# Layer 1: the low half of the turned values is made before the rotary products of the third query head

### What does this kernel compute?

```python
xq = (x @ wq).reshape(bsz, seq_len, 32, 128)
xk = (x @ wk).reshape(bsz, seq_len, 8, 128)
xv = (x @ wv).reshape(bsz, seq_len, 8, 128)
xq = _apply_rope(xq, cos, sin)      # out_r = xr*c - xi*s; out_i = xr*s + xi*c
xk = _apply_rope(xk, cos, sin)
keys, values = jnp.repeat(xk, 4, axis=2), jnp.repeat(xv, 4, axis=2)
scores = einsum('bhqd,bhkd->bhqk', q, k) / sqrt(128) + causal_mask
attn = softmax(scores)
out = einsum('bhqk,bhkd->bhqd', attn, v)
return out.reshape(bsz, seq_len, 32 * 128) @ wo
...
x = x + s * silu(ffn(xn))
```

### What does the change do?

In the slots `p` = 0 VectorE makes the low half of the turned values (`values_lo`) before the rotary products of query head 2 (`rope(order[1])`) and not after them. Nothing else moves; the work is the same.

```diff
@@ -1633,8 +1633,8 @@
                 normalise(s, 0)
                 normalise(s, 1)
                 if p == 0:
+                    values_lo(J)
                     rope(order[1])
-                    values_lo(J)
                     turned_lo(s, 0)
                     turned_lo(s, 1)
                     rope(order[2])
```

### Where does the old version spend its time?

The page is one execution under the profiler, slowest core; times in us unless marked ns, Lnnn a source line. Parts: engine busy times, 40 slices in busy tenths (PEclk is TensorE's granted clock), DMA queues, the critical chain, the costliest instruction groups (busy, mean ns, idle before and its releaser), DMA issues.

```text
span 1215.0 us, 19756 instructions
## 1 busy us (share of the span) xinstructions
PE 1126.3 (93%) x6680; PEld 922.1 (76%) x6680; DVE 856.0 (70%) x2383; ACT 562.9 (46%) x1413; POOL 579.9 (48%) x433
## 2 busy tenths in 40 slices
PE   7997899998999999269999999999999999999998
PEld 5785677876877877147788888788888888888886
DVE  7976676666667675666777677767676767676777
ACT  4435545454455452215544545445535454454343
POOL 5766755353546330444734543626436336355241
PEclk9999899999999999679999999999999999999999
DMA  7266554635444320530110300201102002011021
GB/s 261 86 197 194 166 174 118 186 88 139 144 135 139 106 70 1 207 128 18 53 36 1 87 1 19 70 1 53 35 1 81 8 18 70 2 44 44 1 88 70
DMA packets 47587, 101.37 MB, mean 83 GB/s; under 512 B 6016, under 2 KB 14848, under 8 KB 47488
## 3 DMA queue, kind: packets, MB, share of 16 engines
q1 hardware_dynamic: 47488, 100.11, 27.2%
HBM read 85.40 MB, written 14.68 MB: 82 GB/s over the span
## 4 chain that ended last, share of the span: by engine, by line
PE 33%; DVE 9%; ACT 6%; POOL 4%; issue 3%; DMA 2%; SPq 0%; DVEq 0%; ACTq 0%; POOLq 0%
PE c_gp L144 8%; PE c_gp L146 7%; PE c_gp L145 7%; ACT c_pr L1443 5%; DVE c_cross L1539 3%; PE c_gp L1383 3%; POOL c_w_l L1681 3%; PE c_s_ps L1356 2%; PE c_t_ps L1373 2%; DMA c_w_raw<-in_w 1%; DVE c_p_l L1578 1%; PE c_gp L1387 1%; DVE c_pr L1571 1%; POOL c_q_rot L1691 1%; DVE c_q_rot L1546 1%
## 5 line engine op out<-in xcount | busy, mean ns | idle before, releaser
L144 PE MATMUL c_gp<-xnT_h,c_w_h 128*128 128x512 f32 x384 | 156.1, 406 | 9.3 <-POOL c_w_l L1681 9.3
L146 PE MATMUL c_gp<-xnT_h,c_w_l 128*128 128x512 f32 x384 | 153.1, 399 | 0.0
L145 PE MATMUL c_gp<-xnT_l,c_w_h 128*128 128x512 f32 x384 | 153.0, 398 | 0.0
L1681 POOL TENSOR_TENSOR c_w_l<-c_w_raw,c_w_h 128x512 fp32r<-128x512 f32 x80 | 104.1, 1307 | 70.4 <-ACT c_w_h L1418 70.4
L1443 ACT ACTIVATE c_pr<-c_pr,c_negm 128x128 f32<-128x128 f32 (+1 forms) x256 | 113.0, 443 | 40.6 <-DVE c_negm L1561 40.5
L741 ACT ACTIVATE a_pr<-a_pr,a_negm 128x128 f32<-128x128 f32 (+1 forms) x256 | 98.9, 449 | 57.3 <-DVE a_negm L874 57.3
L1691 POOL TENSOR_TENSOR c_q_rot<-c_q_rot,c_cross 128x512 f32<-128x512 f32 x64 | 82.8, 1293 | 83.6 <-DVE c_q_rot L1546 83.5
L880 DVE TENSOR_TENSOR a_pT_l<-a_t_ps,a_pT_h 128x384 f16<-128x384 f32 x128 | 71.1, 555 | 60.9 <-ACT a_pT_h L747 58.5
L1539 DVE TENSOR_TENSOR c_cross<-c_gp,c_sin 64x512 f32<-64x512 f32 x160 | 110.2, 689 | 3.6
L144 PE MATMUL c_gp<-c_w_h,c_oT_h 128*128 128x512 f32 x256 | 105.1, 410 | 8.3 <-DVE c_v_l L1550 8.1
L1561 DVE CUSTOM_DVE_ANT_0 c_pr<-c_s_ps,c_causal 128x128 f32<-128x128 f32 (+1 forms) x256 | 73.8, 353 | 40.2 <-PE c_s_ps L1356 40.0
(11 more groups left out here) (175 smaller groups left out, 3116.2 us busy)
## 6 DMA issues: line engine op xcount, KB each, us to landing
c_w_raw<-in_w SPq DMA_DIRECT2D x80, 256.0 KB, 2.6
a_qT<-qs SPq DMA_DIRECT2D x64, 128.0 KB, 3.7
a_kT<-qs SPq DMA_DIRECT2D x64, 128.0 KB, 3.8
a_raw_z<-in_gu_z SPq DMA_DIRECT2D x14, 512.0 KB, 4.9
a_raw_w<-in_gu_w SPq DMA_DIRECT2D x14, 512.0 KB, 3.6
a_raw_s<-in_gu_s SPq DMA_DIRECT2D x14, 512.0 KB, 4.3
qs<-a_qs_h SPq DMA_DIRECT2D x16, 256.0 KB, 2.5
qs<-a_qs_l SPq DMA_DIRECT2D x16, 256.0 KB, 2.3
```

The costliest lines, as they stand in the source:

```text
L144: pe.matmul(out, lh, rh, start=(k == ks[0]), stop=False)
L145: pe.matmul(out, lh, rl, start=False, stop=False)
L146: last = pe.matmul(out, ll, rh, start=False, stop=(k == ks[-1]))
L1681: pool.tensor_tensor(w_l[:, u, :], w_raw[:, n % RAW, :], w_h[:, u, :].bitcast(F32), ALU.subtract).then_inc(w_lo, 1)
```

### What were the times without the change?

| what | value |
|---|---|
| time, median of 3 runs | 1214.88 us (1213.05 to 1216.36) |
| the profiled execution's own time | 1217.24 us |
| its span | 1215.0 us |
| TensorE matmuls busy | 1126.3 us (93%) |
| VectorE busy | 856.0 us (70%) |
| ScalarE busy | 562.9 us (46%) |
| GpSimd busy | 579.9 us (48%) |
| mean granted TensorE clock | 0.977 of full speed |

### What was expected?

TensorE was taken to bound even passes from J = 2, splits and weight loads odd passes 3 to 13, VectorE J = 0. Gains 1.9 + 1.3 + 0.6 = 3.8 us, less a little, gave 1211.5 us, 8 in 10 between 1208.0 and 1214.5.

### What happened to the run time?

About level: a run takes 0.34% less time than it did.

| what | before | after |
|---|---|---|
| time, median of 20 runs each | 1215.53 us (1213.05 to 1217.70) | 1211.68 us (1208.86 to 1214.19) |
| ratio, 95% interval | | 0.9966 (0.9959 to 0.9974) |
| the profiled execution's own time | 1217.24 us | 1212.86 us |
| its span | 1215.0 us | 1210.6 us |
| TensorE, VectorE, ScalarE, GpSimd busy | 1126.3, 856.0, 562.9, 579.9 us | 1124.4, 855.6, 562.9, 579.7 us |

The account below looks back on a forecast made before the run.

Parts of the forecast that it names:

- What goes away: Layer 1, slots p = 0: readout ends about 2 us earlier, so TensorE's 15 waits, 8 plainly of 1.0 us, go away.
- What it is worth in the even passes: Seven even passes from J = 2: TensorE sets the time; first matmul 0.51 to 0.24 us, 0.27 us each, 1.9 us.
- What it is worth in the last pass: J = 15, no new weights to split: the chain runs through the readout, the whole 1.0 + 0.27 us is gained.
- The passes that split weights: Odd passes 3 to 13: chain through GpSimd's splits and weight loads; TensorE's 1 us turns into a later wait.
- Pass 0: J = 0: bound by VectorE, whose sum does not change, so no gain.
- The step that failed: pass 1: J = 1, slot p = 0: may give about half of the gain of J = 15, 0.6 us in the sum.
- The price: Slots p = 0: rotary product of head 2 comes 0.61 us later; its takers have room, head 3 is unmoved.
- The way to the slower side: Later head 2 delays GpSimd and ScalarE 0.6 us, 3.6 us in six odd passes: about 1217 us; slower 0.05.
- The sum: All passes of layer 1: 1.9 + 1.3 + 0.6 = 3.8 us gained, less a little that later slots take back.

### Why was the prediction right, and where it missed?

The main cause of the gain is that TensorE gets the PSUM bank of the turned values before it wants it. In layer 1's slots p = 0 the first output tile takes this bank over, and VectorE read it out only after the three rotary operations of query head 2. With the old order and the bank freed early (VectorE reading its operand from SBUF) the kernel took 1210.20 us against 1215.64; with the new order and the bank kept until the rotary products were done it took 1214.59 us. Of the gain, 3.30 us are seen in eight slots p = 0, the seven even passes from J = 2 and the last (a slot's length is taken from VectorE's first reciprocal in it to the first in the next).

- **What goes away.** The forecast was that all the waits at the first output tile vanish. They did: before, TensorE's weight load ahead of that tile's first matmul (PEld in the rows) waited 15 times, 11.8 us in all, and after it no longer waited. The 8 in which the matmul itself waited as well, 8.1 us, are the odd passes (0.65 us in pass 1, 1.07 us in the others).
- **What it is worth in the even passes.** The forecast was 0.27 us in each of the seven from J = 2, 1.9 us, because there the chain runs through TensorE and the first matmul took 0.51 us of it in place of the 0.24 us of the next matmul. The slots became 0.26 to 0.30 us shorter, 1.96 us together. What was removed is a wait that the matmuls' rows do not show: in each of these slots only TensorE's weight load waited, 0.25 or 0.26 us. In pass 10 before:

```profile
966.02 0.19 PEld L144 LDWEIGHTS c_gp<-c_w_h,c_oT_h 128*128 128x128 f32 x1 [0.25 <-DVE c_v_l L1550]
```

- **What it is worth in the last pass.** Pass 15 has no new weights to split. The forecast was 1.3 us, and the slot became 1.34 us shorter; TensorE's weight load had waited 1.31 us.
- **The passes that split weights.** The forecast was that TensorE's 1 us in passes 3 to 13 turns into a later wait. With the change made only in passes 1 and 3 to 13 the kernel took 1215.49 us against 1215.64, though 7.0 us of waits were gone. In pass 9, TensorE's timeline after the change (start, length, operation, idle time before and its releaser) has a new wait at the product of probabilities and values, where there was none:

```profile
929.19 0.50 PE L1383 MATMUL c_gp<-c_p_h,c_v_h 128*128 128x512 f32 x1 [0.51 <-DVE c_p_l L1578]
```

TensorE's weight loads show the whole of it. Before, one waited in this slot for VectorE:

```profile
925.33 0.19 PEld L144 LDWEIGHTS c_gp<-c_w_h,c_oT_h 128*128 128x128 f32 x1 [1.31 <-DVE c_v_l L1550]
```

and after the change two do, 1.30 us together, ahead of the turned probabilities 2 and of the product:

```profile
925.25 0.42 PEld L1373 LDWEIGHTS c_t_ps<-ident,c_pr 128*128 128x128 f32 x4 [0.35 <-DVE c_p_l L1578]
...
929.18 0.19 PEld L1383 LDWEIGHTS c_gp<-c_p_h,c_v_h 128*128 128x128 f32 x1 [0.95 <-DVE c_p_l L1578]
```

Both wait for VectorE to make the low half of the turned probabilities, and the chain after (start, length, what) shows why that comes no earlier: it runs from GpSimd's split and the transfer of new weights behind it through ScalarE and VectorE to the product. The transfer is another one than the chain showed before (that one began at 933.37 us, late in the slot).

```profile
919.39 1.30 POOL c_w_l L1681
920.71 2.63 DMA c_w_raw<-in_w
...
923.89 0.59 ACT c_p_h L1452
...
928.53 0.61 DVE c_p_l L1578
...
929.19 0.97 PE c_gp L1383 x3
```

- **Pass 0.** The forecast was no gain, as VectorE sets the time there and its sum does not change. TensorE had waited 1.4 us for the readout; after the change it waits the same time at the product of probabilities and values, and the slot has its old length within 0.02 us:

```profile
565.96 0.50 PE L1383 MATMUL c_gp<-c_p_h,c_v_h 128*128 128x512 f32 x1 [1.41 <-DVE c_p_l L1578]
```

- **The step that failed: pass 1.** The forecast gave it about half of the last pass's gain, 0.6 us; it gave 0.04 us, and 0.03 us with the change in the odd passes alone. The chain of before ran through the readout and TensorE there, and this was taken for the only tight path. After the change the chain of this slot is another one (start, length, what):

```profile
604.41 1.27 POOL c_w_l L1681
...
605.70 2.53 DMA c_w_raw<-in_w
...
608.78 0.59 ACT c_oT_h L1459
...
609.39 0.55 DVE c_oT_l L1585
...
610.60 0.68 DVE sums L1601
```

GpSimd's split frees the buffer, the next weights are loaded, ScalarE casts them, and only then makes the high half of the output, which stands behind that cast in its order. ScalarE's timeline shows what the cast waited for, before:

```profile
608.98 0.62 ACT L1418 CAST c_w_h<-c_w_raw 128x512 fp32r<-128x512 f32 x1 [2.72 <-DMA c_w_raw<-in_w]
```

and after:

```profile
608.25 0.62 ACT L1418 CAST c_w_h<-c_w_raw 128x512 fp32r<-128x512 f32 x1 [2.66 <-DMA c_w_raw<-in_w]
```

The slot began 0.68 us later before (591.28 us against 590.60), so that the cast began 17.70 us into the slot before and 17.65 us after. So this path was already as long as TensorE's; the chain had shown one of two that ended together, and shortening it left the other.

- **The price.** The forecast was that the rotary product of head 2 comes 0.61 us later and that its takers have room. GpSimd's two sums of pass 10 after the change:

```profile
964.18 1.30 POOL L1691 TENSOR_TENSOR c_q_rot<-c_q_rot,c_cross 128x512 f32<-128x512 f32 x1 [9.52 <-DVE c_q_rot L1546]
...
967.94 1.30 POOL L1691 TENSOR_TENSOR c_q_rot<-c_q_rot,c_cross 128x512 f32<-128x512 f32 x1 [0.46 <-DVE c_q_rot L1546]
```

  From the slot's first reciprocal, at 958.17, they begin after 6.01 and 9.77 us. Before, at 965.45 and 969.78 with the slot at 960.04, it was 5.41 and 9.74 us: the sum of head 2 is 0.60 us later and that of head 3 is where it was. The way to the slower side, 3.6 us lost in the odd passes, did not come about: the new order in odd passes alone cost nothing.
- **The sum.** The forecast was a gain of 3.8 us, less a little that later slots take back; the slots p = 1 took nothing back (0.08 us shorter in all). The seven even passes and the last gave 3.30 us, where 3.2 us were forecast, and the 0.6 us of pass 1 did not come. That the medians differ by 3.85 us all the same is in part luck. All slots together give 3.71 us in the profile, but 0.31 us of it are in passes 3 to 13, whose sum varied from 0.20 us longer to 0.14 us shorter in the other kernels, with either order; and ahead of the first slot, in code that no kernel here changes, the profiled executions lie up to 5 us apart. The ratio's interval, 3.2 to 5.0 us, holds 3.30 us too. The time of 1211.5 us, 0.2 us from the median of 1211.68, was forecast when 1214.88 us (three runs) was known as the time before, which twenty runs put at 1215.53 us: luck as well.

The Trainium skill, in "Perfetto Trace Analysis", section "Optimization Strategy", says that the same gap repeating on the engine that should be saturated can mean that there is not enough SBUF or PSUM for the next tile. The trace agrees that the gap (0.65 to 1.07 us, 8 times) was at the taking over of a PSUM bank; here no further bank was needed, only an earlier readout.

### What carries over to other kernels?

When TensorE waits for a bank, look at what the reading engine does between the bank being ready and the readout; if the work in between has slack of its own, swap the two, and the sum on the reading engine stays the same. Count the gain by passes: a wait is worth its length only where the chain runs through it, and 7 us of waits in passes bound by weight splits were worth nothing. Look at the waits of TensorE's weight loads too: the seven waits of 0.25 us that were worth 1.96 us stand there alone. Where the chain runs through the wait, check the other engines' rows near the end of the stretch for a second path of the same length before the gain is counted.

### What did the runs show that was not expected?

The code ahead of the first slot of layer 1 is the same in all six kernels, and still the first reciprocal of layer 1 came at 551.42 to 556.45 us in the six profiled executions, 5 us apart. The slots that follow repeat far better: the slots p = 0 of the even passes within 0.06 us of each other between kernels in which they do the same, the slots p = 1 within 0.05 us but for one (0.24 us), and the slots p = 0 with weight loads within 0.5 us. A gain of 3.3 us is clear in the slots of a single trace and can be hidden, or doubled, in the difference of two spans.

Where VectorE read both operands of the low half from SBUF, GpSimd's sum for head 2, which ran at the same time, took longer, as in pass 10, before:

```profile
965.45 1.28 POOL L1691 TENSOR_TENSOR c_q_rot<-c_q_rot,c_cross 128x512 f32<-128x512 f32 x1 [8.91 <-DVE c_q_rot L1546]
```

and with the operand from SBUF:

```profile
960.42 1.67 POOL L1691 TENSOR_TENSOR c_q_rot<-c_q_rot,c_cross 128x512 f32<-128x512 f32 x1 [8.90 <-DVE c_q_rot L1546]
```

It was so in all nine slots in which the two ran together, while VectorE's operation kept its 0.68 us there. These slots, the seven even passes from J = 2, pass 0 and the last, kept their gain or their length: 0.4 us more of head 2 on GpSimd cost nothing there.
